# Another order for the 96 contraction rows of the split q and k stacks in an audio tower kernel

## The edit

The destination rows of the copies change, in `stack_up` and in `stack_rotary`. Pair i took the rows from 16 i to 16 i + 15; it now takes the rows i, i + 6, i + 12, up to i + 90. The rotary rows of pair i were 96 + 2 i and the one behind it; they are now 96 + i and 102 + i. Both stacks are laid out in the same way. The sources, the number of the copies, their order, their waits and all other instructions are as before.

```
@@ stack_up
                             if pair[side] == part:
-                                sp.dma_start(stack[par][i * DH:(i + 1) * DH, :],
+                                sp.dma_start(stack[par][i:STACK:len(PAIRS), :],
                                              parts[par][part][:, :]).then_inc(arrived[par].sem, 16)
@@ stack_rotary
                             if pair[side] == part:
-                                sp.dma_start(stack[STACK + i * DR:STACK + (i + 1) * DR, :],
+                                sp.dma_start(stack[STACK + i:STACK_R:len(PAIRS), :],
                                              r_part[part][side * HP:side * HP + ROPE, :]).then_inc(rotary_in.sem, 16)
```

## What the kernel has to compute

```
h = tok(x, W, b, gamma, beta)                  # windows, relu, normalised over batch and time
h = h + attn(layernorm(h), ...)                # causal, 8 heads of 16 + 2 rotary features
h = h + ffn(layernorm(h), ...)                 # 8 experts, top 2 by the gate

# in attn, and once more in every expert (there without mask):
scores = jnp.einsum('bhqd,bhkd->bhqk', q, k) * scale
attn   = jax.nn.softmax(scores, axis=-1)
out    = jnp.einsum('bhqk,bhkd->bhqd', attn, v)
```

## Where the time went without the edit

| | before |
|---|---|
| median of 3 runs | 1018.51 us (1016.65 to 1056.57) |
| span of the profiled execution, slowest core (core 7) | 1018.5 us |
| spans of the eight cores | 1001.3 to 1018.5 us |
| busy: PE, PEld | 855.8 us (84%), 585.2 us (57%) |
| busy: DVE, ACT, POOL | 650.6 (64%), 601.9 (59%), 447.8 us (44%) |
| bytes moved by DMA, mean rate | 73.16 MB, 72 GB/s |
| stack copies | 216 for q_stack, 216 for k_stack, 121.0 KB each |
| median from issue to landing | 5.1 us (q_stack), 5.6 us (k_stack) |

### Its profile

One profiled execution on the slowest core, in us unless ns is written; L12 is line 12 of the kernel. 1 busy time (PEld: TensorE's weight loads), 2 busy tenths in 40 slices (PEclk: granted clock), 3 DMA queues, 4 the chain that ended last, 5 costly groups with the idle time before them and its releaser, 6 DMA issues.

```text
span 1018.5 us, 22183 instructions; the slowest of 8 cores (1001.3 to 1018.5 us)
## 1 busy us (share of the span) xinstructions
PE 855.8 (84%) x7688; PEld 585.2 (57%) x7688; DVE 650.6 (64%) x2270; ACT 601.9 (59%) x1102; POOL 447.8 (44%) x643
## 2 busy tenths in 40 slices
PE   6956537899989998889889988897899977875996
PEld 2422425687675456676755566766645666764443
DVE  2443324887774678887746788877646877765256
ACT  2422234778755567778574667876656666854432
POOL 0001122786642246776532457865413567653011
PEclk9985766888879999999799999999999988987887
DMA  5894137868650085879600676968005586950000
GB/s 133 196 310 58 18 44 76 104 84 101 74 61 1 15 103 71 102 88 101 76 1 5 87 84 87 104 80 105 4 1 67 75 95 79 105 67 1 1 0 10
DMA packets 70790, 73.16 MB, mean 72 GB/s; under 512 B 8199, under 2 KB 67607, under 8 KB 70423
## 3 DMA queue, kind: packets, MB, share of 16 engines
q1 hardware_dynamic: 70391, 71.61, 51.8%
q10 hardware_dynamic: 288, 0.14, 0.1%
HBM read 16.45 MB, written 0.99 MB: 17 GB/s over the span
## 4 chain that ended last, share of the span: by engine, by line
PE 43%; issue 12%; POOL 12%; DVE 11%; DMA 9%; SPq 7%; ACT 5%; DVEq 0%; POOLq 0%; ACTq 0%
PE psum L778 10%; PE psum L727 10%; SPq L347 6%; DMA k_stack<-k_part 5%; PE psum L404 5%; POOL ctx_raw L1404 3%; PE psum L510 3%; PE psum L491 2%; DMA q_stack<-q_part 2%; PE psum L439 2%; POOL xbo L1453 2%; PE psum L454 2%; POOL h1T L1409 2%; PE psum L466 2%; DVE neg_max L1085 2%
## 5 line engine op out<-in xcount | busy, mean ns | idle before, releaser
L1085 DVE TENSOR_REDUCE neg_max<-psum 121x8 bf16<-121x968 f32 x144 | 167.0, 1160 | 63.6 <-PE psum L439 46.6
L1404 POOL TENSOR_TENSOR ctx_raw<-ctx_raw,recip 128x242 f32<-128x242 f32 x144 | 102.4, 711 | 206.0 <-ACT recip L828 205.9
L816 ACT ACTIVATE probs<-psum 121x968 f32<-121x968 f32 x144 | 140.0, 972 | 78.4 <-PE psum L466 78.0
L439 PE MATMUL psum<-k_stack,q_stack 96*121 96x121 bf16 (+1 forms) x1152 | 100.3, 236 | 64.2 <-DMA k_stack<-k_part 29.0
L439 PEld LDWEIGHTS psum<-k_stack,q_stack 96*121 96x121 bf16 (+1 forms) x1152 | 91.0, 151 | 95.8 <-issue 41.0
L999 ACT ACTIVATE h1T<-psum,ecols 128x484 f32<-128x484 f32 x128 | 84.1, 665 | 96.2 <-PE psum L727 92.9
L1385 POOL TENSOR_TENSOR rstd<-veps,minus_half 121x4 f32<-121x4 f32 x64 | 64.6, 1009 | 163.2 <-DVE veps L1069 163.0
L778 PE MATMUL psum<-h1T,w 128*128 128x484 f32 x256 | 129.5, 594 | 2.9 <-ACT h1T L999 2.9
L727 PE MATMUL psum<-x1T,w 128*128 128x484 f32 x256 | 130.0, 599 | 0.0
L823 ACT ACTIVATE log_sums<-sums 128x242 f32<-128x242 f32 x144 | 58.9, 409 | 101.0 <-DVE sums L1099 100.3
L454 PE MATMUL psum<-q_stack,k_stack 96*121 96x121 bf16 (+1 forms) x1152 | 97.7, 233 | 6.5 <-ACT probs L816 6.5
(11 more groups left out here) (142 smaller groups left out, 1447.8 us busy)
## 6 DMA issues: line engine op xcount, KB each, us to landing
q_stack<-q_part SPq DMA_DIRECT2D x216, 121.0 KB, 5.1
k_stack<-k_part SPq DMA_DIRECT2D x216, 121.0 KB, 5.6
x1T<-in_x SPq DMA_DIRECT2D x16, 468.8 KB, 4.9
w<-in_w SPq DMA_DIRECT2D x2, 2048.0 KB, 16.1
out<-acc SPq DMA_DIRECT2D x3, 242.0 KB
wo<-in_wo SPq DMA_DIRECT2D x1, 512.0 KB, 7.6
bo_rows<-in_bo_rows SPq DMA_DIRECT2D x1, 512.0 KB, 8.6
wq<-in_wq SPq DMA_DIRECT2D x1, 512.0 KB, 6.6
```

What stands on the lines that cost most here:

```text
L439: m = pe.matmul(psum[0:T, h // HG, (h % HG) * T:(h % HG + 1) * T], head(q_stack[par], h, b, n), head(k_stack[par], h, b, n), start=h % HG ...
L816: act.activation(probs[b % 2][0:T, :].rearrange("p (a c) -> p a c", a=2), psum[0:T, 2:4, 0:C], ACT.Exp, scale=MLA_SCALE if unit == 0 else ...
L1085: dve.tensor_reduce(neg_max[b % 2][0:T, :].rearrange("p (a h) -> p a h", a=2), psum[0:T, 0:2, 0:C].rearrange("p a (h k) -> p a h k", h=HG) ...
L1404: pool.tensor_tensor(raw[:, :], raw[:, :], recip[b % 2][:, :], ALU.mult).then_inc(scaled.sem, 1)
```

## A guess before measuring

TensorE's work leads, with stack copies in its chain, limited by transfer into neighbouring rows. Gains of 4 (start), 12 (turns with a next group) and 21 us (last turn) sum to 37, so 1018.5 becomes 982 us; range 963 to 1006.

## Measured

Change in run time: -3.9%.

| | before | after |
|---|---|---|
| median of all runs | 1017.58 us | 975.56 us |
| ratio, 95% interval | | 0.9607 [0.9583, 0.9630] |
| profiled execution, slowest core | 1018.5 us (core 7) | 973.6 us (core 2) |
| all cores | 1001.3 to 1018.5 us | 965.7 to 973.6 us |

The change makes the kernel 3.9% faster, 40 us. The ratio compares fast executions with fast ones and leaves out one before, of 1056.57 us. From the page of the changed kernel: its first line, the row of its DMA queue (packets, megabytes, share of the 16 engines' time), and the chain that ended last by engine, which answers to the earlier trace rows.

The account below looks back on a forecast made before the run.

Parts of the forecast that it names:

- The mechanism: Stack builds: a 16.2 us loop of issue, landing and TensorE, with transfers slowed by sixteen engines writing neighbouring rows.
- The landing: Last stack copy of a build: landing falls from 7.1 to about 3.4 us, bounds 2.2 and 7.1.
- The start: First turn's start: the first expert's stack lands 3.7 us earlier while TensorE has nothing else, worth 4 us.
- under 6 us: Sign of success: TensorE's waits for k_stack and q_stack nearly gone, below this size.
- The turns with a next group: Three turns, 200 to 730: three quarters of 15.8 us of stack waits return, 12 us; VectorE and POOL are late next.
- The last turn: Last turn's six builds: starts go from 17.0 to 13.5 us apart, worth 21 us.
- The rotary rows: First rotary copy: TensorE's 7.6 us wait stays, being limited by SP's twelve issues, so gain 0.
- The feed-forward stretches: Feed-forward stretches: TensorE busy 59.30 of 60 us with no stack wait, so gain 0.
- Rival (a): POOL and VectorE take the wait's place; only the last turn gains, 18 us, giving 1000 us; chance 0.12.
- (b): Stack copies: nothing changes, as the 968-byte piece or reading 128 source rows is the limit; 1018 us; chance 0.09.
- (c): Clock: denser work brings a granted 0.80 to two more feed-forward stretches, 1012 us; chance 0.08.
- (d): SP's issue: stepped destinations cost more to issue, at a doubled issue 1074 us; chance 0.04.

Follow-up runs that it names:

- e4: Kernel before, rows unmoved, three of six copies of each side cut to 8 columns except in the very first units: 977.56 us, ratio 0.9679.
- e1: Separate kernel of copies only, destination rows at several distances: 16-row copies land in 3.0 us for neighbours, 2.2 to 2.4 us for every other pattern.
- e5: Separate kernel copying eight rows of 49152 bytes, destination or source distance varied: 8.96 us for neighbouring destinations, 4.6 at distance 4, 9.4 for neighbouring sources.
- e2: Kernel before with only the stack rows stepped as in the change, rotary rows left in place: 971.83 us, ratio 0.9613.
- e7: Kernel before with stepped rows only in the stacks of experts 1 and 2 of the first group: 1005.69 us, ratio 0.9940.
- e10: Kernel before, stepped rows only in unit 0 of each group and experts 3 to 8 of the first three groups: 997.37 us, ratio 0.9852.
- e9: Kernel before, unchanged, run once more on another chip for its profile: 1012.22 us.
- e6: Kernel before with stepped rows only in the last turn's six builds (experts 3 to 8 of the last group): 992.50 us, ratio 0.9821.
- e3: Kernel before with each stack copy's destination on every second row of a block of 32, rotary rows unmoved: 971.64 us, ratio 0.9620.

## Review

### Why the prediction was right, and where it was off

**The mechanism** held. The loop of issue, landing and 1.7 us was closed by the transfers (e4: take bytes away, and the waits go), and these were slow because the engines wrote neighbouring rows (e1: bursts at 108 GB/s to 16 neighbours, 165 to every sixth row; e5: 8.96 us for neighbours, 4.6 at distance 4). The inference from the rotary copies, 16 against 6.1 GB/s for each busy engine, was sound: in e1 the same 968-byte pieces land in 3.0 or 2.2 us by the rows they go to. The issue was not dearer for stepped rows: 0.577 and 0.583 us at the median in e2, as before; in the profile of the change it was 0.592 and 0.596.

**The landing** was put at 3.4 us, "next to the 3.2 minimum", and is 2.4. That step failed: the 3.2 us of an unqueued copy before were themselves the crowded time (3.0 in e1), so they were no floor; the 2.19 us of the rotary copy was the nearer row, since it was a copy to two destination rows only. The lower landing bought little, because the waits were nearly all shorter than 3.7 us.

**The start** was put at 4 us and gave 6 (e7, 4 to 8). By the chains the first score products of expert 1 came 158.10 - 142.93 = 15.2 us after that stack's first issue before, and 154.87 - 145.19 = 9.7 us now. The landing of the q_stack copy in these chains fell from 7.61 to 2.34 us, by 5.3 and not by 3.7: the term took the landing of the second turn before (7.1), and the 3.4 us that failed above. That copies of expert 2, which SP issues right behind, made the landing long before is likely, and no run separates it. The sign "under 6 us" for the waits for k_stack and q_stack was missed as well, at 7.1 us, all of it in this one wait; the prediction's own term leaves 12.5 - 3.7 = 8.8 us of it.

**The turns with a next group** were put at three quarters of 15.8 us, 12, and gave 15 (e10, 13 to 17). Holding back a quarter for VectorE was right in kind, since 15.7 us of its waits came back in the whole run (e9 against e2). The term was mis-sized at its base: 15.8 us is what core 7 waited, the least of all cores. Core 2 of the same execution, from 200 to 730:

```profile
PE psum L439 <- DMA k_stack<-k_part: 21.3, 13, 2.7
...
PE psum L439 <- DMA q_stack<-q_part: 2.7, 2, 1.4
```

That is 24.0 us; cores 0 to 5 waited 18.3 to 24.0 us there, and all cores in e9 18.5 to 23.2. From 160 to 300, in the first of these turns, cores 6 and 7 ran at a granted 0.78 and 0.79, the others at 0.92 to 0.94, and from 200 to 300 cores 6 and 7 waited 3.6 and 4.7 us, cores 0 to 5 6.1 to 9.3. A slower TensorE that reaches the stacks later would wait less, so the lower clock is a likely cause of that part. It is not all: from 390 to 520, at 0.95, core 7 waited 4.9 us and the others, at 0.95 to 0.97, 6.1 to 9.0, and why stays open. The sum also left out that TensorE's batches ran faster (10.5 us of busy time in the whole run, e9 against e2).

**The last turn** was put at 21 us and gave 18 (e6, 16 to 20). The period of 13.5 us between 12.4 and 14.0 was too short: it is 14.4 us, a little beyond POOL's 14.0. The prediction looked to POOL for the next limit; from 800 to 880 now TensorE waits 7.4 us for VectorE's maximum, for which it did not wait from 820 to 920 before, and 3.0 us for POOL's tile against 2.7. No engine is busy for 14.4 us of a build (TensorE 12.5, VectorE 11.9, POOL 11.4), and which chain sets the period stays open. Six times 2.6 us is 15.6 us, and by the experiment some 2 us lie behind the last build.

**The rotary rows** at 0 held (e2). **The feed-forward stretches** at 0 held for the work, but not in the first pair of profiles: core 7 ran its last one at 1.00 instead of 0.80, 68.69 us busy at 0.80 would be 68.69 x 0.80 = 55 at 1.00, up to 13 us, which the prediction had in its range (8 us) and not in its sum. It is part of why the profiled spans are 45 us apart (1018.5 to 973.6) where the medians are 42 and the ratio says 40; e9 did not show the 0.80 again.

The sum came out at 37 us against 39 to 40, because a last turn taken 3 us too high stood against two terms that were 2 and 3 us too low: that the sum is so near is partly luck. Rival (a) had the right kind of give-back but the wrong place, and its 1000 us was far off; (b) was refuted by e1, e4 and e5; in (c) the mean granted clock rose instead of falling, from 0.893 to 0.929 over the cores to 0.942 to 0.949; it fell in the last feed-forward stretch of cores 0 to 5, but e2 had 0.98 to 1.00 there, and that denser work lowers the clock no run shows; (d) did not occur.

### What to carry to other kernels

Where DMA engines are busy all the time at a third of the rate that they reach elsewhere (here 114 against 342 GB/s), look at which partitions the copies name, on both sides, before counting bytes: here a step in the destination's rows cost no issue time (0.58 us in e2, as before), and every second row was enough (median landing 2.4 us in e3). Price such a repair by the waits it can remove, place by place, and cap each by the next chain's period. An unqueued transfer of the slow kind (3.0 us in e1) is no lower bound for the repaired one (2.2 to 2.4). And read the waits on more than the slowest core: here the core with the lowest clock (0.893) was the slowest (1018.5 us), and from 200 to 730 it waited least for the copies (15.8 us).

### What was not expected of the hardware

Reading is crowded as writing is: with spread destination rows, a copy of 0.393 MB from eight neighbouring source rows took 9.4 us, against 4.6 us from rows at distance 4. And more distance can be slower: destination rows 8 apart took 5.36 us and rows 4 apart 4.6, rows 12 apart 5.03 and rows 16 apart 5.51.
